# Step 0 of a graph network: the last 640 targets taken in five pieces of 128 instead of a window of 512 and one of 128

## The diff under test

In step 0 alone, the window of targets 5632 to 6143 becomes four of 128, so that with the last one there are 15 arrivals for 13 windows before. Each has its own count of slabs to wait for, its own two loads of 128 columns, its own sum, gates, cell and column. Steps 1 to 4 keep their 13 windows; the other hunks shift semaphore counts by the two extra turns (`EXTRA`).

```diff
+ARRIVALS = [(n * WIN, WIN) for n in range(FULL_WINDOWS - 1)] + [(k * P, P) for k in range(4 * FULL_WINDOWS - 4, TILES)]
+EXTRA = len(ARRIVALS) - WINDOWS
...
-            done(v.tensor_copy(slab_row[:], psum[0:1, BELOW, WIN // P - 1:WINDOWS * (WIN // P):WIN // P]), windows_step)
+            wide = FULL_WINDOWS - 1
+            done(v.tensor_copy(slab_row[:, :wide], psum[0:1, BELOW, WIN // P - 1:wide * (WIN // P):WIN // P]), windows_step)
+            done(v.tensor_copy(slab_row[:, wide:], psum[0:1, BELOW, wide * (WIN // P):TILES]), windows_step)
...
+        def turn_of(t, n):
+
+            return n + t * WINDOWS + (EXTRA if t else 0)
+
+        def own_tiles(j):
+
+            a, width = ARRIVALS[j]
+            return min(a // P, TAIL), min((a + width) // P, TAIL)
...
-        LEAVES_EARLY = [j for j in range(WINDOWS) if min(4 * j, TAIL) >= LOADS[0][1]]
+        LEAVES_EARLY = [j for j in range(len(ARRIVALS)) if own_tiles(j)[0] >= LOADS[0][1]]
...
-            for n, (_, width) in enumerate(wins):
+            for n, (first_column, width) in enumerate(ARRIVALS):
...
-                    sp.dma_start(counts[:, a:b, :width], cells[n][:, a:b, :width]).then_inc(wave_loaded[half], 16)
+                    column = first_column % WIN
+                    sp.dma_start(counts[:, a:b, :width], cells[first_column // WIN][:, a:b, column:column + width]).then_inc(wave_loaded[half], 16)
...
-            for j, (_, width) in enumerate(wins):
+            for j, (_, width) in enumerate(ARRIVALS):
...
-                bank, end = early_bank(what, width), min(4 * j, TAIL)
-                with_own = 4 * j < TAIL
+                bank, (end, own_end) = early_bank(what, width), own_tiles(j)
+                with_own = end < own_end
```

More of the change, by code:

```diff
@@ L567, in describe_edges @@
         no_run = sb("no_run_in", [P, 1], F32)
-        slab_row = sb("slab_of_last_edge", [1, WINDOWS], I32)
+        slab_row = sb("slab_of_last_edge", [1, len(ARRIVALS)], I32)
         keys_in, iotas = sem("keys_again_in"), sem("iotas")
@@ L826, in later, with at, tiles_at @@
             return t > 0 or not isinstance(n, int) or n > 0
-        def at(n, width):
-            return bass.ds(n * WIN, width)
+        def at(t, n, width):
+            return slice(ARRIVALS[n][0], ARRIVALS[n][0] + width) if t == 0 else bass.ds(n * WIN, width)
+        def tiles_at(t, n, width):
+            return slice(ARRIVALS[n][0] // P, (ARRIVALS[n][0] + width) // P) if t == 0 else bass.ds(n * 4, width // P)
+        def turn_of(t, n):
[3 more added lines that the diff above has]
+            return min(a // P, TAIL), min((a + width) // P, TAIL)
         early = []
-        for j in range(WINDOWS):
+        for j in range(len(ARRIVALS)):
             early.append(("column", j, j))
@@ L915, in _ @@
             for half in range(2):
-                sp.wait_ge(*last_read(half, ("window", WINDOWS - 1)))
+                sp.wait_ge(*last_read(half, ("window", len(ARRIVALS) - 1)))
                 for w in range(WINDOWS):
@@ L928, in _ @@
             sp.dma_start(counts[:, a:b, :], cells[0][:, a:b, :]).then_inc(loaded[1], 16)
-            sp.wait_ge(sums_copied, WAVES * WINDOWS)
+            sp.wait_ge(sums_copied, turn_of(WAVES, 0))
             sp.dma_start(mem["x1"][:], dram["x"].rearrange("(k p) f -> p k f", p=P)).then_inc(x_in, 16)
@@ L977, in half @@
             def half(t, n, width, which):
-                g = n + t * WINDOWS
+                g = turn_of(t, n)
                 if which == 0 and later(t, n):
@@ L981, in half @@
                 if isinstance(n, int) and n == 0:
-                    pe.wait_ge(low_done, t * G + (7 if which == 0 else G))
-                pe.wait_ge(loaded[which], (g - WAVES * WINDOWS) * 16 + 16)
+                    pe.wait_ge(low_done, t * G + EXTRA + (7 if which == 0 else G))
+                pe.wait_ge(loaded[which], (g - turn_of(WAVES, 0)) * 16 + 16)
                 a, b = LOADS[which]
@@ L992, in gates @@
             def gates(t, n, width):
-                g = n + t * WINDOWS
+                g = turn_of(t, n)
                 pe.wait_ge(sums_copied, g + 1)
-                if t:
+                if t == 1:
+                    pe.wait_ge(h_copied, sum(a < (n + 1) * WIN for a, _ in ARRIVALS))
+                elif t:
                     pe.wait_ge(h_copied, g - (WINDOWS - 1))
-                hw = h[:, at(n, width)]
+                hw = h[:, at(t, n, width)]
                 for bank, gate in ((R, 0), (Z, 1)):
@@ L1047, in ring_turn @@
                 if q >= place["rim", 0, None]:
-                    pe.wait_ge(sums_copied, WINDOWS + early[q][1] + 1)
+                    pe.wait_ge(sums_copied, turn_of(1, early[q][1]) + 1)
                 elif q >= 0:
                     pe.wait_ge(early_step.sem, q + 1)
-            for j, (_, width) in enumerate(wins):
+            for j, (_, width) in enumerate(ARRIVALS):
                 if j:
@@ L1065, in _ @@
                 ring_turn(what)
-                bank, end = early_bank(what, width), min(4 * j, TAIL)
-                with_own = 4 * j < TAIL
+                bank, (end, own_end) = early_bank(what, width), own_tiles(j)
+                with_own = end < own_end
                 cut = LOADS[0][1]
                 if end:
-                    pe.wait_ge(low_done, G + end // 4)
+                    pe.wait_ge(low_done, G + min(j, FULL_WINDOWS - 1))
                     last = accumulate(bank, parts[1], own(0, min(end, cut)), width, True, not with_own and end <= cut)
@@ L1078, in _ @@
                     pe.wait_ge(low_done, G + j + 1)
-                    last = accumulate(bank, parts[1], own(end, end + 4), width, end == 0, True)
+                    last = accumulate(bank, parts[1], own(end, own_end), width, end == 0, True)
                 last.then_inc(early_done, 1)
@@ L1097, in rim @@
                 if n == 0:
-                    pe.wait_ge(low_done, 2 * G - 1)
+                    pe.wait_ge(low_done, G + len(ARRIVALS) - 1)
                 accumulate(bank, parts[1], [(TAIL + i, a + i) for i in range(4)], width, True, False)
                 if n == 0:
-                    pe.wait_ge(low_done, 2 * G)
+                    pe.wait_ge(low_done, G + len(ARRIVALS))
                 last = accumulate(bank, parts[1], [(TILES - 1, a + 4)], width, False, True)
@@ L1140, in lift_sums @@
             def lift_sums(t, n, width):
-                g = n + t * WINDOWS
+                g = turn_of(t, n)
                 if t:
-                    act.wait_ge(half_done[1], g - WAVES * WINDOWS + 1)
+                    act.wait_ge(half_done[1], g - turn_of(WAVES, 0) + 1)
                 else:
@@ L1159, in cell @@
                 act.wait_ge(h_done, g + 1)
-                A(h[:, at(n, width)], fresh[:, :width], ACT.Copy).then_inc(h_copied, 1)
+                A(h[:, at(t, n, width)], fresh[:, :width], ACT.Copy).then_inc(h_copied, 1)
             def high(t, n, width):
                 if t < STEPS - 1:
-                    m_high(parts[(t + 1) % 2], bass.ds(n * 4, width // P), width // P, n + (t + 1) * WINDOWS)
+                    m_high(parts[(t + 1) % 2], tiles_at(t, n, width), width // P, turn_of(t, n) + G)
             def first(t):
@@ L1176, in body @@
                 high(t, n - 1, WIN)
-            for n, (_, width) in enumerate(wins):
+            for n, (_, width) in enumerate(ARRIVALS):
                 lift_sums(0, n, width)
@@ L1247, in rim_sums @@
                 dve.wait_ge(early_done, place[what] + 1)
-                dve.wait_ge(gates_done, WINDOWS + n)
+                dve.wait_ge(gates_done, turn_of(1, n))
                 if n == 0:
@@ L1251, in rim_sums @@
                 v.scalar_tensor_tensor(out=sums[:, :width], in0=early_bank(what, width), scalar=unscale[:, 1:2].bitcast(F32),
-                                       in1=partial[:, at(n, width)], op0=ALU.mult, op1=ALU.add).then_inc(sums_copied, 1)
+                                       in1=partial[:, at(1, n, width)], op0=ALU.mult, op1=ALU.add).then_inc(sums_copied, 1)
             def cell(t, n, width, between=lambda: None):
-                g = n + t * WINDOWS
-                hw = h[:, at(n, width)]
+                g = turn_of(t, n)
+                hw = h[:, at(t, n, width)]
                 dve.wait_ge(gates_acted, g * 2 + 2)
@@ L1270, in cell @@
                     dve.wait_ge(h_copied, g)
-                    dve.wait_ge(m_done, g + G if t < STEPS - 1 else STEPS * G)
+                    dve.wait_ge(m_done, g + G if t < STEPS - 1 else STEPS * G + EXTRA)
                 v.tensor_tensor(fresh[:, :width], diff[:, :width], new[:, :width], ALU.add).then_inc(h_done, 1)
@@ L1275, in low_part @@
                 if t < STEPS - 1:
-                    m_low(parts[(t + 1) % 2], bass.ds(n * 4, width // P), width // P, n + (t + 1) * WINDOWS)
+                    m_low(parts[(t + 1) % 2], tiles_at(t, n, width), width // P, turn_of(t, n) + G)
             def first(t):
@@ L1288, in early_sum @@
                 kind, w_, _ = what
```

(4 more changed lines are left out.)

## What the kernel has to compute

```python
dst = minimum((6250 * uniform(200000) ** 2).astype(int32), 49999)   # then sorted, src with it
def step(h, w):                                  # five times
    m = h @ w
    agg = segment_sum(m[src], dst, num_segments=n_nodes)
    gi = agg @ gru_wih.T + gru_bih
    gh = h @ gru_whh.T + gru_bhh
    r = sigmoid(ir + hr); z = sigmoid(iz + hz); n = tanh(i_n + r * h_n)
    return (1 - z) * n + z * h
...
agg = segment_max(hw[rel, src] + bias[rel], dst) # the second layer
```

## The kernel as it stood

| | |
|---|---|
| median of 3 runs | 6047.72 us (6044.51 to 6051.66) |
| the profiled execution's own time | 6047.1 us |
| its span | 6045.4 us |
| mean granted TensorE clock | 0.677 of full speed |
| PE busy | 2188.1 us (36%) |
| DVE busy | 1904.4 us (32%) |
| POOL busy | 3081.6 us (51%) |

### Profiler output for the unedited kernel

The page is one execution under the profiler, slowest core; times in us unless marked ns, Lnnn a source line. Parts: engine busy times, 40 slices in busy tenths (PEclk is TensorE's granted clock), DMA queues, the critical chain, the costliest instruction groups (busy, mean ns, idle before and its releaser), DMA issues. The chain is left out here.

```text
span 6045.4 us, 32737 instructions
## 1 busy us (share of the span) xinstructions
PE 2188.1 (36%) x10027; PEld 1132.9 (19%) x10027; DVE 1904.4 (32%) x3520; ACT 364.3 (6%) x571; POOL 3081.6 (51%) x3202
## 2 busy tenths in 40 slices
PE   0112541402233546789999999810000000000000
PEld 0112530201111222344444444400000000000000
DVE  9998972100000010132111111623232222323222
ACT  0100001100000000021111111400000000000000
POOL 0004777777777777600000000067777777777776
PEclk9655555656666778899999999855555555555555
DMA  9301000101112323536777776333323333333332
GB/s 429 158 0 39 0 0 22 43 0 46 50 54 64 96 88 113 151 87 212 234 223 235 225 232 200 141 110 105 102 99 107 100 107 100 105 103 100 107 100 91
DMA packets 501774, 692.56 MB, mean 115 GB/s; under 512 B 107461, under 2 KB 450630, under 8 KB 486454
## 3 DMA queue, kind: packets, MB, share of 16 engines
q1 hardware_dynamic: 397686, 500.79, 24.7%
q0 software_dynamic: 101984, 106.70, 6.7%
q10 hardware_dynamic: 2016, 84.02, 3.2%
HBM read 474.09 MB, written 217.20 MB: 114 GB/s over the span
## 5 line engine op out<-in xcount | busy, mean ns | idle before, releaser
L1533 POOL DMA_INDIRECT gathered<-scratch_table,table_index x1568 | 1490.0, 950 | 1900.6 <-ACTq L1496 1400.3
L118 POOL DMA_INDIRECT scratch_counts<-cells x1568 | 1526.8, 974 | 514.5 <-issue 510.8
L1569 DVE SCALAR_TENSOR_TENSOR best<-best,cap_slots,gathered 128x128 f32<-128x128 f32 x1568 | 554.7, 354 | 1390.0 <-DMA gathered<-scratch_table,table_index 1337.9
L1037 PE MATMUL banks<-counts_window,m_parts 128*128 128x512 f16 (+1 forms) x2548 | 575.6, 389 | 856.9 <-DMA counts_window<-scratch_counts 838.6
L988 PE MATMUL banks<-counts_window,m_parts 128*128 128x512 f16 (+1 forms) x3822 | 791.5, 367 | 14.1 <-ACT sums L1148 12.0
L1597 PE MATMUL banks<-identity,all_through_spread 128*128 128x128 f32 x1 | 0.5, 474 | 2003.8 <-DVE all_through_spread L1580 2003.8
L1258 DVE SCALAR_TENSOR_TENSOR difference<-banks,packed,gate_r 128x512 f32<-128x512 f32 (+1 forms) x65 | 46.8, 719 | 1854.1 <-ACT gate_z L1156 1854.1
L1037 PEld LDWEIGHTS banks<-counts_window,m_parts 128*128 128x128 f16 x2548 | 249.8, 102 | 1177.5 <-issue 904.1
L988 PEld LDWEIGHTS banks<-counts_window,m_parts 128*128 128x128 f16 x3822 | 359.5, 98 | 444.9 <-issue 37.9
L1597 PEld LDWEIGHTS banks<-identity,all_through_spread 128*128 128x128 f32 x1 | 0.2, 181 | 2003.9 <-DVE all_through_spread L1580 2003.9
L724 PE MATMUL banks<-one_hot_low,one_hot_high 128*64 128x128 bf16 x1536 | 183.8, 313 | 135.8 <-DVE one_hot_high L652 135.8
(11 more groups left out here) (233 smaller groups left out, 1969.5 us busy)
## 6 DMA issues: line engine op xcount, KB each, us to landing
counts_window<-scratch_counts SPq DMA_DIRECT2D x48, 3200.0 KB, 11.9
counts_window<-scratch_counts SPq DMA_DIRECT2D x48, 3072.0 KB, 11.4
scratch_maxima<-best SPq DMA_DIRECT2D x98, 1024.0 KB, 4.1
scratch_counts<-zeros ACTq DMA_DIRECT2D x13, 6272.0 KB, 99.5
counts_window<-scratch_counts SPq DMA_DIRECT2D x55, 512.0 KB, 6.0
scratch_counts<-cells POOLq DMA_INDIRECT x1568
scratch_table<-table_rows SPq DMA_DIRECT2D x49, 512.0 KB, 2.6
gathered<-scratch_table,table_index POOLq DMA_INDIRECT x1568, 2.5
```

The source lines that it names most:

```text
L118: nc.gpsimd.indirect_dma_start(out=dram["counts"], out_offset=bass.IndirectOffsetOnAxis(ap=indices[:, s, j:j + 1], axis=0), in_=counts[:, ...
L1037: last = mm(bank, source[:, k, i, :], counts[:, at_, :width], start=(is_first and n == 0 and i == 0), stop=(is_last and n == len(places) - ...
L1533: nc.gpsimd.indirect_dma_start(out=rows[:, slot, j, :], out_offset=None, in_=dram["table"], in_offset=bass.IndirectOffsetOnAxis(ap=mem["ta ...
L1569: v.scalar_tensor_tensor(out=best[:, slot, j, :], in0=before, scalar=cap_slots[:, slot, j:j + 1], in1=rows[:, slot, j, :], op0=ALU.min, op ...
```

## Expected

A chain through SyncE's load and TensorE, not the scatter, was taken to bound the changed stretch: 87 us for five turns + 5 for late loads - 88.8 before, about 3 us slower, 6051 us; 8 chances in 10 for 6035 to 6067.

## Measured

About level: a run takes 0.41% more time than it did.

The changed kernel takes 6070.41 us (median of six, 6065.57 to 6078.33) against 6046.11 us of the kernel before in the same runs. The ratio is 1.0041, with a 95% interval of 1.0031 to 1.0051, so the change costs 24 us. The profiled execution took 6065.57 us, the fastest of the six, and its span is 6063.8 us, 18.4 us more than before.

A forecast was written before the change was run, and what follows sets the result against it.

The forecast's parts named there:

- What bounds the stretch: From window 10's rows done (2541.6) on, SyncE's load and TensorE set the time, not the scatter; finer waits alone gain nothing.
- A turn of 17.4 us: Each of five turns in a row after the buffer comes free: 15.2 us plus 1.5 plus 0.7, 87 us for five.
- The late landing before hit loads that ran beside the last slab; the first two pieces load there too, and I allow 5 us for them: Late loads at the scatter's end: 14.06 us of TensorE waiting before, 5 us allowed for the first two pieces after.
- The strongest way to the other side: Halves do not hinder each other, no load late: five turns 76 us, 6035 us; faster by over 0.2% had chance 0.15.

The follow-up runs named there:

- the two pieces of 256: Changed kernel with spare cells spread, targets 5632 to 6143 as two pieces of 256 in place of four of 128, loads one after the other: 6028.08 us, ratio 0.9971.

## Afterwards

### Why the prediction missed

The forecast was 6051 us, within 6035 to 6067, and the time is 6070.41 us: slower, as the sum said, but by 24 us in place of 3.

**The main cause.** Some 22 of the 24 us come from loading, summing and using five narrow pieces one after the other in a buffer that is freed only by the piece before. Each turn takes 17.6 to 19.5 us, and 12.7 when TensorE waits for no load. This is shown in two ways. In both kernels a stall of the DMA loads at the scatter's end, described below, was removed by spreading the scatter's spare cells, to which every edge writes that is not the last of its cell of the count matrix. The pieces were still 22 us slower than the wide window (6059.12 against 6036.85 us). When the pieces were also put side by side in the buffer, so that they load ahead, that loss was gone (ratio to the kernel before 0.9968, against 1.0006 for the pieces one after the other and 0.9971 for the wide window). In the traces of these three the stretch from the free buffer to the last column is 70.0, 93.1 and 74.9 us. How much of an exposed load is its latency and how much the lower rate of narrow rows was not separated.

**What bounds the stretch: right for the second half, not for the first.** The prediction said that the load and TensorE, not the scatter, set the time there, and that finer waits gain nothing, because the buffer is free only at 2541.6, when the slabs of the four pieces have been issued. That holds for the second half of the buffer. The first half was free earlier, and there the wide window had waited 13.9 us for the scatter: its load was issued at 2539.09, and that of the first narrow piece at 2534.47. So the finer waits did start one load 4.6 us sooner. In the time this is not seen: even with the loads ahead and no stall, splitting the window gave nothing measurable (0.9968 against 0.9971).

**A turn of 17.4 us: slightly short.** This price of one narrow piece was put together from 15.2 us of one turn, 1.5 for both halves loading together and 0.7 for the low clock. Four turns without the stall took 19.2, 17.6, 19.0 and 17.8 us, 18.4 on average. Five would be 92 us, not 87. One part of the gap is the low clock, 0.50 in the stretches where TensorE waits, which is the level of 1.2 GHz: the 98 matmuls of a sum take 5.63 us without a wait ahead of them and 6.9 to 8.3 us after one of 3 to 4 us. That is 1.3 to 2.7 us a turn (landing of the second half included), not 0.7.

**The failed step: "The late landing before hit loads that ran beside the last slab; the first two pieces load there too, and I allow 5 us for them".** This was the term for loads that land late at the scatter's end, and its place and its size were both wrong. The loads beside the last slab were fast, 349 GB/s in the kernel before. The stall begins when the scatter ends, at about 2557, and holds the loads at 20 to 50 GB/s until about 2577. The first piece's loads were in by then. The second was issued into it, at 2558.46, and its turn took 34.6 us, some 16 more than the others. So the stall's term is 16 us where 5 were allowed, 11 of the 16 us by which the stretch was underestimated (108.2 us against 92 predicted); the turns are the other 5. The forecast was 21 us short in all, and the last 5 of them lie outside the stretch and have no place in the traces.

**Where the stall comes from.** The scatter's last five to six indirect DMAs carry 704 padding edges, edges that only fill the slab up and whose 2-byte writes went to neighbouring spare cells. With the spare cells 3136 bytes apart the slow tail is gone, and the wide-window kernel takes 18 us less (ratio 0.9971, 0.9962 to 0.9981). GpSimd ends its issuing in the same way in both, so the end of the issuing is not the cause. Nor did the loads queue behind the scatter's own packets: in the changed kernel none of them was recorded between 2559 and 2577.5, while the loads moved 29 GB/s. The Trainium skill, "DMA: Bandwidth & Descriptors", section "Specifications", says that a transfer below 512 bytes makes the DMA engine read, modify and write. Every write of this scatter is of that kind, and loads stalled only at the neighbouring ones, so the rule alone doesn't predict the stall. Whether the engines wait for each other on one line of memory was not tried. It is also open why loads still ran at 349 GB/s until about 2557, although the first of those last DMAs had gone out at about 2551.

**Why both kernels paid for the stall.** Wide, about nine tenths of two loads of 6272 KB together were in when it began, and the sum of the first half ran during it; 14 us of it were exposed. With narrow pieces it met a load that had just been issued, and no other work was at hand; about 16 us were exposed. The difference between the kernels is therefore hardly the stall's, although the longest wait in the changed kernel's trace, 19.91 us, points there. The stall is most of why the forecast was off; the turns are most of why the kernel became slower, as 14 us of stall were already in the time before.

**The strongest way to the other side did not occur.** The prediction's main rival, 6035 us, had five turns of 15.2 us, with halves that do not hinder each other. Even without the stall no turn in a row was below 17.6 us. The turn of 15.2 us that this was read from had the load of its first half issued 8 us ahead of the second, behind the wide window's column.

### What to carry to other kernels

Before a window is split so that its parts can start earlier, look at what frees the buffer. If the parts load one after another into the same place, each pays an exposed load and the slow start of TensorE again, and it is the loading ahead that has to be made first. A turn read from a trace holds the overlap that its neighbour gave it, so take a price per turn only from turns in a row. When one large wait in the trace after seems to explain a loss, look in the trace before for the same wait: here it stood in both, and removing it from both left the loss as it was.

### What the runs showed of the hardware

**Scatter writes to neighbouring small cells slow other DMAs down.** After about 700 2-byte writes to side-by-side addresses at the end of a scatter, plain loads on SyncE's queue ran at 20 to 50 GB/s for 15 to 20 us, and one issue on that queue took 15.81 us. With the cells 3136 bytes apart the same issue took 1.27 us, and in the wide-window kernel the same number of writes left the loads at full rate (348 GB/s until 2560).

**Narrow rows load at a lower rate.** Loads of 512 f16 columns (1024-byte rows) ran at 349 GB/s. In stretches of 2.5 us they ran at 290 to 316 with 256 columns and at 218 to 248 with 128; for the first microseconds of a load they were faster, up to 350 and 294 GB/s. First the rows of the two pieces of 256, then those of four pieces of 128, both with spread cells:

```profile
2567.50:2570.00 2.50, 0.00 (x0) 0.00 (x0) 0.82 (x2) 0.23 (x1) 0.00 (x0) 0.87 1.16 290
2570.00:2572.50 2.50, 1.72 (x9) 1.25 (x10) 0.00 (x0) 0.00 (x0) 0.00 (x0) 0.50 1.16 290
```
```profile
2567.50:2570.00 2.50, 0.00 (x0) 0.00 (x0) 0.55 (x2) 0.08 (x1) 0.00 (x0) 1.00 1.36 233
2570.00:2572.50 2.50, 1.22 (x12) 1.25 (x13) 0.00 (x0) 0.00 (x0) 0.00 (x0) 0.50 1.38 221
```

TensorE had stood idle since about 2567.3 in both, and in the second row of each the granted clock is 0.50, at the end of a wait of 3.5 to 4 us. The Trainium skill, "DMA: Bandwidth & Descriptors", section "Why small descriptors are slow (HBM only)", puts the overhead of a 256-byte descriptor at 27%. The trace agrees roughly: 218 to 248 GB/s is 29 to 38% below 349, and the 294 at the start of a load is 16% below.
